# Weight matrices and x laid out by partition on the host, in a transformer layer with two mixture-of-experts FFNs

### What is the reference?

```python
def ffn(x):      # 15 experts, top 3, D = H = 1024
    shared = relu(x @ sW1 + sb1) @ sW2 + sb2
    probs = softmax(x @ router_W + router_b)
    top_p, top_i = top_k(probs, 3)
    cw = scatter(top_p at top_i)                     # tokens x 15, else 0
    h = relu(einsum('nd,edh->neh', x, eW1) + eb1)
    ye = einsum('neh,ehd->ned', h, eW2) + eb2
    return shared + einsum('ned,ne->nd', ye, cw)

def attn(x):     # 16 heads of 64, band of +-32 tokens
    q, k, v = x @ Wq.T + bq, x @ Wk.T + bk, x @ Wv.T + bv
    return banded_softmax_attention(q, k, v) @ Wo.T + bo

x = x + 0.5 * ffn(layernorm(x))                      # x: 1 x 16384 x 1024, float32
x = x + attn(layernorm(x))
x = x + 0.5 * ffn(layernorm(x))
```

### Which lines change?

Weights and x are laid out by the host so that a partition's share is contiguous: for a weight matrix, row p holds the eight rows p, 128 + p, ... of the old one (32 KB), and rows lie 34 KB apart (WP = 8704 elements of 4 bytes); for x, [128, 17, 1024]. The copies in wb have rows of 16 KB that lie 17 KB apart (before, 16 KB apart). A read of a weight matrix has 128 runs of 32 KB where it had 1024 of 4 KB, a read of a quarter of x has 128 of 16 KB where it had 512 of 4 KB. A quarter of a conversion to wb takes 16 * c0 to 16 * (c0 + cn), that is 32 partitions with all their elements, where it took 2 of the 8 chunks of all 128 partitions. Bytes, order and number of the transfers stay.

```diff
--- before.py
+++ after.py
@@ -16,6 +16,7 @@
 P = 128
 D = 1024
 DC = 8
+WP = DC * D + 512
 TOWN = 2048
 HALO = 32
 TX = TOWN + 2 * HALO
@@ -92,31 +93,31 @@
 
 
 def emit(nc, book):
-    x = nc.dram_tensor("x", [TX, D], F32, kind="ExternalInput").ap()
+    x = nc.dram_tensor("x", [P, 17, D], F32, kind="ExternalInput").ap()
     cbt = nc.dram_tensor("cbt", [P, 512], F32, kind="ExternalInput").ap()
     cft = nc.dram_tensor("cft", [P, NCF], F32, kind="ExternalInput").ap()
     masks = nc.dram_tensor("masks", [P, 3, 192], F32, kind="ExternalInput").ap()
-    WqT = nc.dram_tensor("WqT", [D, D], F32, kind="ExternalInput").ap()
-    WkT = nc.dram_tensor("WkT", [D, D], F32, kind="ExternalInput").ap()
-    WvT = nc.dram_tensor("WvT", [D, D], F32, kind="ExternalInput").ap()
-    WoT = nc.dram_tensor("WoT", [D, D], F32, kind="ExternalInput").ap()
+    WqT = nc.dram_tensor("WqT", [P, WP], F32, kind="ExternalInput").ap()
+    WkT = nc.dram_tensor("WkT", [P, WP], F32, kind="ExternalInput").ap()
+    WvT = nc.dram_tensor("WvT", [P, WP], F32, kind="ExternalInput").ap()
+    WoT = nc.dram_tensor("WoT", [P, WP], F32, kind="ExternalInput").ap()
     colb = nc.dram_tensor("colb", [P, 24], F32, kind="ExternalInput").ap()
     bv = nc.dram_tensor("bv", [1, D], F32, kind="ExternalInput").ap()
     bo = nc.dram_tensor("bo", [1, D], F32, kind="ExternalInput").ap()
     rW = nc.dram_tensor("rW", [D, NE], F32, kind="ExternalInput").ap()
     rbias = nc.dram_tensor("rbias", [NE], F32, kind="ExternalInput").ap()
-    sW1 = nc.dram_tensor("sW1", [D, D], F32, kind="ExternalInput").ap()
-    sW2 = nc.dram_tensor("sW2", [D, D], F32, kind="ExternalInput").ap()
+    sW1 = nc.dram_tensor("sW1", [P, WP], F32, kind="ExternalInput").ap()
+    sW2 = nc.dram_tensor("sW2", [P, WP], F32, kind="ExternalInput").ap()
     sb2 = nc.dram_tensor("sb2", [1, D], F32, kind="ExternalInput").ap()
-    eW1 = nc.dram_tensor("eW1", [NE, D, D], F32, kind="ExternalInput").ap()
-    eW2 = nc.dram_tensor("eW2", [NE, D, D], F32, kind="ExternalInput").ap()
+    eW1 = nc.dram_tensor("eW1", [NE, P, WP], F32, kind="ExternalInput").ap()
+    eW2 = nc.dram_tensor("eW2", [NE, P, WP], F32, kind="ExternalInput").ap()
     eb1 = nc.dram_tensor("eb1", [P, DC * NE], F32, kind="ExternalInput").ap()
     eb2 = nc.dram_tensor("eb2", [NE, D], F32, kind="ExternalInput").ap()
     out = nc.dram_tensor("out", [TOWN, D], F32, kind="ExternalOutput").ap()
 
     zd1 = nc.dram_tensor("zd1", [TX + 1, D], BF16).ap()
     zd3 = nc.dram_tensor("zd3", [TOWN + 1, D], BF16).ap()
-    wb = nc.dram_tensor("wb", [NE + 1, 2, P, DC * D], BF16).ap()
+    wb = nc.dram_tensor("wb", [NE + 1, 2, P, WP], BF16).ap()
     Yd1 = nc.dram_tensor("Yd1", [NB1 * P, D], F32).ap()
     Yd3 = nc.dram_tensor("Yd3", [NB3 * P, D], F32).ap()
 
@@ -295,9 +296,8 @@
         def convert(g, e, m, c0, cn):
 
             W = (eW1, eW2)[m]
-            g.dma_start(wb[e, m].rearrange("p (c n) -> p c n", n=D)[:, c0:c0 + cn, :],
-                        W[e].rearrange("(c p) n -> p c n", p=P)[:, c0:c0 + cn, :]
-                        ).then_inc(*cvt[e].up("end", 16))
+            a, b = 16 * c0, 16 * (c0 + cn)
+            g.dma_start(wb[e, m, a:b, 0:DC * D], W[e, a:b, 0:DC * D]).then_inc(*cvt[e].up("end", 16))
 
         def load_wb(sy, tag):
             u = units[tag]
@@ -310,14 +310,14 @@
             if u - 4 in last_user:
                 s, key = last_user[u - 4]
                 sy.wait_ge(*s.at(key))
-            sy.dma_start(ring[:, u % 4].rearrange("p c n -> p (c n)"), wb[e, m - 1]
+            sy.dma_start(ring[:, u % 4].rearrange("p c n -> p (c n)"), wb[e, m - 1, :, 0:DC * D]
                          ).then_inc(*wh[u % 4].up(u, 16))
 
         def keep_shared(sy, m):
 
             u = units[("p1", "s", m)]
             sy.wait_ge(*wl[u % 4].at(u))
-            sy.dma_start(wb[NE, m - 1], ring[:, u % 4].rearrange("p c n -> p (c n)")
+            sy.dma_start(wb[NE, m - 1, :, 0:DC * D], ring[:, u % 4].rearrange("p c n -> p (c n)")
                          ).then_inc(*swst[m - 1].up("end", 16))
 
         def issue_w(g, tag, src):
@@ -327,7 +327,7 @@
             if u - 4 in last_user:
                 s, key = last_user[u - 4]
                 g.wait_ge(*s.at(key))
-            g.dma_start(ring[:, u % 4], src.rearrange("(c p) n -> p c n", p=P)).then_inc(*wl[u % 4].up(u, 16))
+            g.dma_start(ring[:, u % 4].rearrange("p c n -> p (c n)"), src[:, 0:DC * D]).then_inc(*wl[u % 4].up(u, 16))
 
 
         def ffn(ps, nch, early, cap, zd, Yd, nblk, subs, load_x, first_w, converted, next_w, split):
@@ -683,10 +683,10 @@
                 cnt = s.alloc_register(f"rows_of_expert_act_{ps}")
                 if load_x:
                     for g in range(4):
-                        s.dma_start(R[:, 4 * g:4 * g + 4, :],
-                                    x[512 * g:512 * g + 512, :].rearrange("(j p) d -> p j d", p=P)
+                        s.dma_start(R[:, 4 * g:4 * g + 4, :].rearrange("p j d -> p (j d)"),
+                                    x[:, 4 * g:4 * g + 4, :].rearrange("p j d -> p (j d)")
                                     ).then_inc(*xs[g].up("x", 16))
-                    s.dma_start(R[0:2 * HALO, 16, :], x[TOWN:TX, :]).then_inc(*xs[4].up("x", 16))
+                    s.dma_start(R[0:2 * HALO, 16, :], x[0:2 * HALO, 16, :]).then_inc(*xs[4].up("x", 16))
                 for it in seq:
                     k = it[0]
                     if k == "st":
@@ -1122,8 +1122,7 @@
                             if e:
                                 g.wait_ge(*fbm2.at((ps, e - 1, nch - 1, 1)))
                             for m, W in ((2, eW1), (3, eW2)):
-                                g.dma_start(ring[:, m], W[e].rearrange("(c p) n -> p c n", p=P)
-                                            ).then_inc(*fbw.up((ps, e), 16))
+                                g.dma_start(ring[:, m].rearrange("p c n -> p (c n)"), W[e, :, 0:DC * D]).then_inc(*fbw.up((ps, e), 16))
 
                     @blk.sync
                     def _(sy):
@@ -1881,23 +1880,33 @@
     def cols(b):
         return np.asarray(b, f).reshape(DC, P).T
 
+    def rows(w):
+        out = np.zeros((P, WP), f)
+        out[:, 0:DC * D] = w.reshape(DC, P, D).transpose(1, 0, 2).reshape(P, DC * D)
+        return out
+
+    def stacks(w):
+        out = np.zeros((NE, P, WP), f)
+        out[:, :, 0:DC * D] = w.reshape(NE, DC, P, D).transpose(0, 2, 1, 3).reshape(NE, P, DC * D)
+        return out
+
     eb1 = np.asarray(L0_ffn_eb1, f).reshape(NE, DC, P).transpose(2, 1, 0)
     common = {
-        "WqT": np.ascontiguousarray(np.asarray(L0_attn_Wq, f).T),
-        "WkT": np.ascontiguousarray(np.asarray(L0_attn_Wk, f).T),
-        "WvT": np.ascontiguousarray(np.asarray(L0_attn_Wv, f).T),
-        "WoT": np.ascontiguousarray(np.asarray(L0_attn_Wo, f).T),
+        "WqT": rows(np.asarray(L0_attn_Wq, f).T),
+        "WkT": rows(np.asarray(L0_attn_Wk, f).T),
+        "WvT": rows(np.asarray(L0_attn_Wv, f).T),
+        "WoT": rows(np.asarray(L0_attn_Wo, f).T),
         "colb": np.ascontiguousarray(np.concatenate(
             [cols(L0_attn_bq), cols(L0_attn_bk), cols(L0_ffn_sb1)], axis=1)),
         "bv": np.asarray(L0_attn_bv, f).reshape(1, D),
         "bo": np.asarray(L0_attn_bo, f).reshape(1, D),
         "rW": np.asarray(L0_ffn_router_W, f),
         "rbias": np.asarray(L0_ffn_router_b, f),
-        "sW1": np.asarray(L0_ffn_sW1, f),
-        "sW2": np.asarray(L0_ffn_sW2, f),
+        "sW1": rows(np.asarray(L0_ffn_sW1, f)),
+        "sW2": rows(np.asarray(L0_ffn_sW2, f)),
         "sb2": np.asarray(L0_ffn_sb2, f).reshape(1, D),
-        "eW1": np.asarray(L0_ffn_eW1, f),
-        "eW2": np.asarray(L0_ffn_eW2, f),
+        "eW1": stacks(np.asarray(L0_ffn_eW1, f)),
+        "eW2": stacks(np.asarray(L0_ffn_eW2, f)),
         "eb1": np.ascontiguousarray(eb1.reshape(P, DC * NE)),
         "eb2": np.asarray(L0_ffn_eb2, f),
     }
@@ -1905,13 +1914,13 @@
     for c in range(NCORE):
         m = dict(common)
         a = c * TOWN
-        xc = np.zeros((TX, D), f)
+        xc = np.zeros((17 * P, D), f)
         xc[0:TOWN] = x[a:a + TOWN]
         if c > 0:
             xc[TOWN:TOWN + HALO] = x[a - HALO:a]
         if c < NCORE - 1:
             xc[TOWN + HALO:TX] = x[a + TOWN:a + TOWN + HALO]
-        m["x"] = xc
+        m["x"] = np.ascontiguousarray(xc.reshape(17, P, D).transpose(1, 0, 2))
         m["cbt"], m["cft"], m["masks"] = const_tables(c)
         in_maps.append(m)
     return in_maps
```

### What did one profiled run look like?

The page is one execution under the profiler, slowest core; times in us unless marked ns, Lnnn a source line. Parts: engine busy times, 40 slices in busy tenths (PEclk is TensorE's granted clock), DMA queues, the critical chain, the costliest instruction groups (busy, mean ns, idle before and its releaser), DMA issues. The chain is left out here.

```text
span 2033.9 us, 30226 instructions; the slowest of 8 cores (2011.0 to 2033.9 us)
## 1 busy us (share of the span) xinstructions
PE 1652.7 (81%) x10299; PEld 834.9 (41%) x10299; DVE 699.5 (34%) x1323; ACT 749.0 (37%) x1490; POOL 446.2 (22%) x427
## 2 busy tenths in 40 slices
PE   1778979997999871687999998589989979898791
PEld 0434434443444331444545553434444435444340
DVE  4283112111211125445554343472222212122267
ACT  2512322222223211356777666412433334333220
POOL 1002111111111103244543344002121111110163
PEclk9898989999999895898999997799999989999895
DMA  9997999999999989369987889974888796978598
GB/s 246 227 123 143 200 195 238 183 200 190 233 180 210 188 185 221 121 114 150 149 145 111 100 105 191 176 97 158 264 182 270 236 230 210 210 247 168 191 334 296
DMA packets 129130, 387.35 MB, mean 190 GB/s; under 512 B 11093, under 2 KB 11349, under 8 KB 124856
## 3 DMA queue, kind: packets, MB, share of 16 engines
q0 software_dynamic: 94944, 221.39, 63.7%
q1 hardware_dynamic: 31816, 154.94, 21.1%
q10 hardware_dynamic: 2192, 8.65, 1.4%
HBM read 431.80 MB, written 138.02 MB: 280 GB/s over the span
## 5 line engine op out<-in xcount | busy, mean ns | idle before, releaser
L525 PE MATMUL bk<-m,m 128*128 128x512 bf16 (+2 forms) x2112 | 431.9, 366 | 32.9 <-issue 19.9
L542 PE MATMUL bk<-m,m 128*128 128x512 bf16 x1888 | 443.8, 389 | 17.0 <-DVE m L987 13.5
L987 DVE COPY m<-bk 128x512 f32<-128x512 f32 x270 | 181.3, 689 | 458.9 <-PE bk L542 291.0
L525 PEld LDWEIGHTS bk<-m,m 128*128 128x128 bf16 x2112 | 200.5, 100 | 253.9 <-issue 59.1
L542 PEld LDWEIGHTS bk<-m,m 128*128 128x128 bf16 x1888 | 183.4, 100 | 229.9 <-issue 46.2
L678 ACT ACTIVATE m<-bk,m 128x512 bf16<-128x512 f32 (+1 forms) x264 | 173.9, 660 | 276.1 <-PE bk L525 275.3
L746 ACT COPY m<-bk 128x1024 bf16<-128x1024 bf16 x135 | 135.0, 1014 | 335.0 <-PE bk L652 335.0
L1067 POOL DMA_INDIRECT m<-zd,m x105 | 101.5, 967 | 430.0 <-PE bk L652 238.1
L996 DVE TENSOR_TENSOR m<-bk,m 128x512 f32<-128x512 f32 (+1 forms) x66 | 42.2, 686 | 379.5 <-PE bk L668 379.5
L1391 PE MATMUL bk<-m,m 128*128 128x256 bf16 (+1 forms) x1088 | 134.4, 280 | 30.5 <-ACT m L1527 14.9
L1663 POOL TENSOR_TENSOR m<-m,m 128x768 bf16<-128x768 bf16 x64 | 105.3, 1645 | 191.3 <-DVE m L1640 191.3
(11 more groups left out here) (169 smaller groups left out, 1674.5 us busy)
## 6 DMA issues: line engine op xcount, KB each, us to landing
m<-eW POOLq DMA_DIRECT2D x38, 2048.0 KB, 30.6
Yd<-m SPq DMA_DIRECT2D x135, 512.0 KB, 8.1
m<-wb SPq DMA_DIRECT2D x30, 2048.0 KB, 12.8
wb<-eW POOLq DMA_DIRECT2D x72, 512.0 KB, 10.8
m<-x ACTq DMA_DIRECT2D x4, 2048.0 KB, 23.1
zd<-m SPq DMA_DIRECT2D x32, 256.0 KB, 10.2
wb<-eW POOLq DMA_DIRECT2D x4, 2048.0 KB, 66.2
out<-m SPq DMA_DIRECT2D x16, 512.0 KB, 6.8
```

Of the source, the lines that this page charges most:

```text
L525: mm = pe.matmul(bank[2 + n % 2][:, 0:w], wt[:, c, dh * P:(dh + 1) * P], XT[:, c, 0:w] if subs[i][2] == 4 else XT5[:, c, :], start=(c == 0 ...
L542: mm = pe.matmul(ybank[q % 3], H[:, c, b * P:b * P + P], wt[:, c, 512 * n:512 * n + 512], start=(c == 0), stop=(c == DC - 1))
L987: v.tensor_copy(Ys[yb % 2][:, 512 * n:512 * n + 512], ybank[q % 3]).then_inc(*yev.up((ps, q)))
```

### How long did it take before?

| | |
|---|---|
| time, median of 3 runs | 2040.23 us (2036.32 to 2059.98) |
| span of the profiled execution, slowest core | 2033.9 us (cores: 2011.0 to 2033.9) |
| TensorE (PE) busy | 1652.7 us, 81% |
| VectorE (DVE), ScalarE (ACT), GpSimd (POOL) busy | 34%, 37%, 22% |
| DMA packets | 129130, of which 124856 under 8 KB |
| share of the 16 DMA engines' span: q0, q1, q10 | 63.7%, 21.1%, 1.4% |
| mean granted TensorE clock, core 1 | 0.918 |

### What was predicted before the run?

TensorE, busy for 81% of the span, was taken to set the pace. Savings of 17 + 7 + 10 + 5 = 39 us, cut to about 22 us for the clock, led to 2018 us, range 1970 to 2070 us.

### Did it help?

Change in run time: +4.5%.

| | before | after |
|---|---|---|
| time, median | 2064.32 us (6 runs, with the three told above) | 2131.28 us (6 runs) |
| ratio after to before | | 1.0448, 95% interval 1.0369 to 1.0527 |
| span of the profiled execution, slowest core | 2033.9 us | 2135.8 us |
| spans of the cores | 2011.0 to 2033.9 | 2096.9 to 2135.8 |

The medians hold some runs that other causes lengthened; the ratios here leave those out, so the ratio is the measure. The change made the kernel 4.5% slower. Core 1 is the slowest core of before; it is used for both kernels from here on (its span is 2121.1 us after).

The account below looks back on a forecast made before the run.

Parts of the forecast that it names:

- a weight load lands sooner: In the expert stretch of the first FFN, weight loads should land in some 22 us instead of 32.7 us.
- q0's share: Share of the sixteen DMA engines taken by q0, 80.5% in the first FFN's expert stretch, should fall by a third.
- The price of a long read: A 32 KB read on q0 was to take 0.9 to 1.1 us, against 1.7 us for eight of 4 KB.
- The wait for gathered rows: TensorE's wait for gathered rows, 34.2 us in all, was to lose half, counted as 17 us.
- waiting for the first shared weight: TensorE's 10.2 us wait for the first shared weight was to go, counted as 10 us.
- The wait for stores: TensorE's 13.5 us wait for VectorE's copies to Ys, which wait for stores, was to lose half, counted as 7 us.
- The start: TensorE's longest wait at the start, 32.7 us, was to shrink by 5 us, beside 10 from the first shared weight.
- The granted clock: TensorE's granted clock, 0.918 before, might take back some of the 39 us saved, leaving about 22 us.
- The strongest way to a slower end: Long q0 packets delay Yd stores from 8.7 to some 15 us; 4 us per 30 experts, 2160 us; slower over 2%: 0.16.

### Why was the prediction wrong?

The prediction was 2018 us, a gain of 1%, with a range up to 2070 us; the kernel took 2131 us, 1.0448 times the time of before (1.0369 to 1.0527).

**The main cause.** Reads of 32 KB in one packet on GpSimd's queue q0 hold each DMA engine for 1.77 us in the mean (4 KB: 0.22 us; both from the packets and shares of 60 to 120 us), 1.48 us in a load into SBUF and 2.38 us in a copy from DRAM to DRAM, and the engines serve the queues by turns, one packet each. SyncE's short stores then advance by one packet of 2 or 4 KB for each long read: 527 packets of q1 beside 528 of q0 in 60 us. With every run cut back to 4 KB, and the order by partition, the 34 KB between rows and the copies' layout left as they were after the change, the ratio to before is 0.9933 (0.9894 to 0.9972), so that all of the loss hangs on the length of the runs. The Trainium skill, "DMA: Bandwidth & Descriptors", section "Queues, rings and completion order", says that a DMA engine goes round-robin between its queues at the granularity of packets; by that rule, the traces agree: 46 and 46 packets in 5 us with stores of 4 KB packets, 50 and 50 with 2 KB packets.

**Where the time came from.** On core 1, 59.7 of the 87.2 us more lie before the first expert matmul of FFN 1. The normalized rows z go through four buffers, and a buffer is written again only when its store to DRAM is done; ScalarE waited for these stores for 62.1 us in this stage instead of 13.4, up to 21.7 us at a time, and TensorE's transposes waited for ScalarE. With 4 KB runs for the weights that are read in this stage alone, ScalarE's wait is 13.5 us, the first expert matmul starts at 180.6 instead of 233.3 us (173.6 before), and the ratio is 1.0111 (1.0046 to 1.0176). Another 26.5 us lie in the experts of FFN 1, where VectorE fills two buffers Ys with result blocks, each only when its last store to DRAM is done: there, TensorE waited for VectorE's copies for 60.0 us instead of 10.1. That is 49.9 us more, and the same instructions kept it busy for 10.4 us more, at a lower granted clock (0.93 instead of 0.96 in this stage); against it stand the 34.2 us of waiting for gathered rows that are gone here. In FFN 3 nothing is lost (534.5 us in both kernels, though TensorE's wait for VectorE's copies there is 11.8 instead of 3.4 us); the weights of eleven of its fifteen experts and the shared ones come by q1 from wb, the bf16 copies in DRAM, in packets of 16 KB in both kernels. That this spares it was not tested.

**Step by step.**

- That a weight load lands sooner was right: 16.3 us instead of 32.7 (22 was forecast), and q0's share in FFN 1's experts fell from 80.5% to 67.1%, by a sixth, where a third was forecast.
- The price of a long read was mis-sized. It was put at 0.9 to 1.1 us, from 16 KB packets of another queue and another stage that cast nothing. In the head a 32 KB packet took 1.48 us in a load into SBUF, where eight packets of 4 KB took 1.75 us, so that the length saved about 15% and not the forecast 40% or so; in the copies of expert 12 from DRAM to DRAM it took 2.38 us beside 2.36, and the length saved nothing. In 300 to 700 us q0's engine time for a MB written fell by 14%: 86 us for a MB (0.671 x 6400 / 50.07) beside 99 (0.805 x 6400 / 51.81).
- The wait for gathered rows was to fall by 17 us; it fell by 31, from 34.2 to 2.9 us. The direction was right. The 10 us of waiting for the first shared weight went too, as forecast.
- The wait for stores was to fall by 7 us. It rose by 58 us (13.5 to 71.8), of which 50 in FFN 1's experts. This is the step that failed, together with the next: the sum took faster loads as relief for every transfer, while a store beside them pays for the length of their packets.
- The start was to give back 15 us, 10 of them from the first shared weight. It lost 60. The constants, short loads beside x's packets of 16 KB, ended their wait after 33.8 us instead of 16.7, and the transposes began at 49.8 us instead of 32.7. But that is the small part: with 4 KB runs for x alone the transposes began at 33.6 us and the first expert matmul still only at 224.6, against 233.3. The stores of z were not in the sum at all.
- The granted clock was to take back some 17 of the 39 us saved. It did fall, from 0.918 to 0.909 on core 1, and TensorE's busy time rose by 19.9 us, but with nothing saved to take it from.
- The strongest way to a slower end was told as it came: a long packet ahead of each 4 KB packet of a store, more than two Ys buffers hide. It was sized at 4 us for each of 30 experts, 120 us. In FFN 1 the wait rose by 49.9 us, 3.3 us for each of the fifteen experts, so the size was near, though the stage grew by 26.5 us only, as the wait for gathered rows went. In FFN 3 it rose by 8.4 us and the stage did not grow, and the head, with 59.7 us, was missing from it. That its 2160 us are not far from the measured 2131 is luck: the sum has the fifteen experts of FFN 3, which lost nothing, and leaves out the head. It was given 16% for what should have been the likeliest case, as its numbers (8 packets at 1.09 us against buffers that just hid an 8.7 us store) were all in the prediction.
- Of the attention's 8.1 us more, 4.7 are busy time of TensorE; what lengthened it was not tested.

### What carries over to other kernels?

Before lengthening the runs of a bulk transfer, look at what short transfers of other queues run beside it, and price one of them as its packets for each engine times the bulk packet's duration; where a small ring of buffers waits for such a store, that product against the ring's slack decides. Long runs are worth it where the short transfers beside them are few or have time; where they have not, 4 KB runs kept the time of before (0.9933), and 8 KB runs came to 1.0017 (0.9977 to 1.0057), about 1% above the 4 KB runs. A queue's share that falls is no gain by itself: it fell from 63.7% to 55.6% here, in a kernel that became 4.5% slower.

### What did the runs show of the hardware?

- Two queues with work on the same DMA engines moved the same number of packets, whatever their lengths: 528 and 527 (32 KB reads beside mostly 2 KB stores, and within one of each other in every 10 us from 50 to 120 us), 330 and 326 (8 KB), 46 and 46, 50 and 50. A store's bandwidth beside 32 KB reads halved when its packets did, 0.19 and 0.10 MB in 5 us.
- A packet of a load that the DMA casts from float32 to bf16 on its way to SBUF took 0.22 us at 4 KB, 0.41 us at 8 KB and 1.48 us at 32 KB in the head: it goes nearly by bytes, and a longer run saved little. From DRAM to DRAM, with the same cast, it took 0.295 us at 4 KB and 2.38 us at 32 KB, and a longer run saved nothing.
- Rows 34 KB apart in DRAM, read in runs of 4 KB with a gap behind each, cost nothing against a plain row-major matrix: 0.9933 (0.9894 to 0.9972).
